# A two-layer decoder on one core: layer 1's feed-forward down projection in half-precision parts, and layer 0's weight splits, copies and one projection at other places in their queues

## The chip, the cores and the metric

The kernel runs on one core of one Trainium2 chip. The metric is the device time of one execution in microseconds (us), a median over runs. Nothing is computed on the host but a layout of the inputs.

## The reference, cut to what matters

Eight sequences of 256 tokens with 256 channels pass through two decoder layers. Each layer has a mixer, a cross attention and a feed-forward block, with a LayerNorm after every residual sum. Layer 0 has an RWKV mixer, softmax attention with 16 heads, and a mixture of 2 shared and 16 routed experts, of which 4 count for a token. Layer 1 has a Mamba-2 mixer, an mLSTM cross attention and a feed-forward block whose two weight matrices are replaced by their signs, times a mean of absolute values:

```
h   = gelu(al1 * (z @ sign(w1).T) + b1)      # 256 -> 1024
out = al2 * (h @ sign(w2).T) + b2            # 1024 -> 256, al2: one number per output channel
z   = LayerNorm(z + out)
```

The change touches the second of these lines, and the order of work in layer 0.

## The kernel before, in words

Two sequences (`s` = 0, 1) make a turn. Layer 0 runs turns 0 to 3 one after the other, in three stages each: RWKV, attention, experts ("moe"). Layer 1 runs the same eight sequences as turns 4 to 7, with their steps interleaved: `PE_ORDER`, `ACT_ORDER`, `DVE_ORDER` and `POOL_ORDER` are lists, written out, of the steps that each engine works off in order. A word such as `3.up.1.6` is layer 1's turn 3 (that is turn 7), step `up`, sequence 1, block 6 of the hidden channels. A minus sign as turn stands for work done once. Every engine is a queue: an instruction that waits for a semaphore holds all that is behind it.

Names that the steps below need:

- `carve_m`: the arena of a sequence in layer 1; its last piece is `hTb(s)`, the hidden activations h, 1024 channels by 256 tokens, in single precision. `hTh` and `gl` come with the change.
- `take`: gives a matmul its bank of PSUM and waits until the bank's last content has been read. Layer 1's `zg`, `scan`, `out`, `read`, `up` and `down` steps share the two banks of ring "b", (4, 5).
- `group`: a chain of matmuls that accumulate in one place; nearly all projections are issued from it, on line L498.
- step `up` of TensorE (`ffn_up`): 8 half-precision matmuls for two blocks of 128 hidden channels; step `up` of ScalarE: two Gelus of 128x256 (L1386) that read them. Step `down` of TensorE: 16 single-precision matmuls (`rowproj` with `w2T`); step `down` of VectorE (`ffn_out`): the residual sum (L1988) and the statistics of the last LayerNorm, `ln6`. Step `ztc` turns the normed activations for `ffn_up`; on GpSimd it adds `b2` (L2192).
- `sign_turns`, `scaled_signs`: turn the signs of `w2` and store them times `al2` in `w2T`, once.
- Layer 0's weights are kept as sums of two half-precision parts. GpSimd makes the parts at the start, in chunks of 128x512: `halves` (9 chunks, the experts' up weights), `halfd` (9, down), `halfk`, `halfv`, `halfq`, `halfo` (4 each, attention). A chunk is one L2166, one L2168, one L2170 and two L2173. It works in `half`, which is the tile `z2[1]`. After `halfv` come the `lows` of turn 0: for each pair of experts one L2144 (the lower part of the experts' activations), for which TensorE's `expert_down` waits.
- The moe stage of TensorE begins with the first `expert_up`, a turn of the last attention output (`turn_out`, L701), the output projection of sequence 1 (`out_proj(1)`: 48 matmuls, in turn 0 16 single-precision ones), and two more `expert_up`; then the first `expert_down`.
- At the seam of the layers ScalarE makes `ln_rstd` of both sequences for `ln_3` (L1096, L1098), then `arow` and `nw` (L1316, L1319), and then copies the turned inputs of layer 1 from PSUM, `load.0` and `load.1` (L1102 into `xT`).

Of the kernel before, what the change touches and what calls it, by code (L numbers as in the profile page):

```python
# [114 lines left out]
ACT_ORDER = steps("""  # L115
    -.arow -.nw 0.load.0 0.load.1 0.in.0.2 -.al.0 0.in.0.0 -.al.1 0.zg.1.2 -.tr.0.1.4 0.zg.0.2 0.conv.0.2 0.dt.0
    0.in.1.4 0.conv.0.0 -.tr.0.0.0 0.in.0.4 0.zg.1.0 0.conv.1.4 0.in.1.2 0.conv.0.4 0.zg.0.0 1.load.0 0.conv.1.2
    0.in.1.0 0.dt.1 0.decay.0.0 0.decay.0.3 0.decay.0.2 0.conv.1.0 1.dt.0 0.decay.0.1 -.tr.0.1.0 1.load.1
    -.tr.0.0.4 0.decay.1.0 1.dt.1 0.sq.0.2 0.sq.0.0 0.decay.1.3 0.rms.0 1.in.0.4 0.ln4.0 1.in.0.2 1.zg.0.0
    1.conv.0.4 0.decay.1.2 0.ztb.0 1.in.0.0 1.zg.0.2 1.conv.0.2 1.conv.0.0 0.gates.0 0.sq.1.2 2.load.0  # L120
    0.decay.1.1 1.decay.0.0 1.decay.0.1 0.sq.1.0 1.decay.0.2 1.in.1.4 0.rms.1 0.cell.0.0 1.conv.1.4 1.in.1.0
    0.ln4.1 0.nrm.0 0.read.0.0 0.cell.0.1 1.decay.0.3 1.in.1.2 1.sq.0.0 1.conv.1.0 0.ztb.1 1.zg.1.0 0.read.0.1
    1.conv.1.2 1.sq.0.2 1.rms.0 0.heads.0 0.gates.1 2.dt.0 1.zg.1.2 2.load.1 0.ln5.0 2.in.0.2 2.in.0.4
    1.decay.1.2 1.ln4.0 2.conv.0.2 2.zg.0.0 2.conv.0.4 2.in.0.0 1.decay.1.0 1.ztb.0 2.dt.1 2.zg.0.2 2.conv.0.0
    1.decay.1.3 1.gates.0 0.ztc.0 1.decay.1.1 3.load.0 1.sq.1.2 0.nrm.1 0.cell.1.1 0.up.0.6 1.sq.1.0 3.dt.0
    1.rms.1 0.read.1.1 0.cell.1.0 0.up.0.0 0.up.0.2 0.read.1.0 1.cell.0.1 1.nrm.0 2.decay.0.0 0.up.0.4 0.heads.1
    1.ln4.1 2.decay.0.2 2.in.1.4 2.in.1.2 2.zg.1.2 1.cell.0.0 0.ln5.1 2.conv.1.4 1.ztb.1 2.conv.1.2 1.read.0.0
    0.ln6.0 0.ztc.1 1.gates.1 2.in.1.0 0.up.1.0 0.up.1.4 2.decay.0.3 0.up.1.6 0.up.1.2 2.decay.0.1 1.read.0.1
# [2279 lines left out]
```

## Time and profile before

| | us |
|---|---|
| median of 3 runs | 1199.19 (1198.45 to 1211.37) |
| the profiled execution | 1202.34 |
| its span in the trace | 1200.6 |
| TensorE busy | 1129.4 (94%) |
| VectorE, ScalarE, GpSimd busy | 819.3, 687.6, 322.1 |
| mean granted TensorE clock | 0.965 of 2.4 GHz |

Times in the rows below are counted from the start of the span. 1.7 us of the profiled execution lie outside of its span. Busy time of TensorE is modelled from overlapping records, so the idle time before a row tells more than the share. Layer 0 fills the span up to about 764 us, layer 1 the rest.

### The profile page before, as it was taken

The numbers are of one execution on the slowest core, as the hardware profiler recorded it, in microseconds if no ns is written. First come the engines' busy times: TensorE is split into PE (matmuls) and PEld (weight loads), VectorE is DVE, ScalarE is ACT, GpSimd is POOL, SyncE is SP. The second block draws the span as 40 slices with busy tenths as digits, with TensorE's granted clock in tenths as the row PEclk, the third lists the DMA queues.
The fourth block names the chain that finished last, engine by engine and source line by source line (L and its number), as shares of the span: only waits on it lengthen the run. The fifth ranks groups of instructions, "written<-read, shape, count | busy, mean of one in ns | idle before, by whom it ended". The sixth has DMA issues, their size and how long they took to land.

```text
span 1200.6 us, 23661 instructions
## 1 busy us (share of the span) xinstructions
PE 1129.4 (94%) x8692; PEld 936.4 (78%) x8692; DVE 819.3 (68%) x2589; ACT 687.6 (57%) x1435; POOL 322.1 (27%) x354
## 2 busy tenths in 40 slices
PE   7999979999999999999999989899999999999996
PEld 6768858767888877888877878678788878888874
DVE  5726528884658784658783658888777868696663
ACT  4247535336655436656436657586658876958562
POOL 5699987940026100027200004200001000000000
PEclk9999989999999999999999999889978999998998
DMA  8200000100000100000101010300010100011000
GB/s 337 94 18 1 2 1 1 54 19 2 1 2 2 53 19 1 2 2 2 36 19 61 15 35 20 106 1 1 2 27 1 28 27 10 1 27 36 19 10 18
DMA packets 21393, 33.33 MB, mean 28 GB/s; under 512 B 11424, under 2 KB 12192, under 8 KB 20128
## 3 DMA queue, kind: packets, MB, share of 16 engines
q1 hardware_dynamic: 21280, 31.82, 7.8%
q8 instruction: 72, 1.18, 0.4%
q14 instruction: 41, 0.34, 0.1%
HBM read 27.62 MB, written 4.19 MB: 26 GB/s over the span
## 4 chain that ended last, share of the span: by engine, by line
PE 67%; POOL 10%; DVE 9%; ACT 8%; issue 3%; DMA 2%; SPq 1%; DVEq 0%; POOLq 0%; ACTq 0%
PE ps L498 42%; POOL wts L2166 3%; PE ps L654 3%; POOL z L2170 3%; POOL wts L2173 3%; DVE z L1625 2%; DMA wts<-in_down 2%; PE ps L671 2%; PE ps L672 2%; PE ps L646 2%; PE ps L913 1%; PE ps L644 1%; POOL z L2168 1%; PE ps L513 1%; PE ps L670 1%
## 5 line engine op out<-in xcount | busy, mean ns | idle before, releaser
L498 PE MATMUL ps<-wts,arena 128*128 128x256 f32 (+2 forms) x1008 | 199.5, 355 | 11.7 <-issue 6.0
L2144 POOL TENSOR_TENSOR pq<-pq 128x512 f16<-128x512 f32 x72 | 83.7, 1164 | 428.6 <-ACT pq L1238 428.5
L498 PE MATMUL ps<-arena,wts 128*128 128x256 f16 (+1 forms) x1344 | 185.7, 291 | 8.5 <-DVE arena L1439 6.4
L498 PEld LDWEIGHTS ps<-wts,arena 128*128 128x128 f32 (+1 forms) x1008 | 152.1, 153 | 49.0 <-issue 6.9
L498 PEld LDWEIGHTS ps<-arena,wts 128*128 128x128 f16 (+1 forms) x1344 | 150.3, 113 | 30.9 <-DVE arena L1439 6.8
L1625 DVE SCALAR_TENSOR_TENSOR z<-ps,small,z 128x256 f32<-128x256 f32 x256 | 123.9, 484 | 22.7 <-PE ps L498 5.7
L498 PE MATMUL ps<-wts,pq 128*128 128x256 f16 x864 | 107.8, 275 | 12.9 <-POOL pq L2144 9.8
L1510 DVE CUSTOM_DVE_ANT_0 pq<-ps,mb 128x128 f32<-128x128 f32 x128 | 36.8, 287 | 106.8 <-PE ps L646 106.2
L498 PEld LDWEIGHTS ps<-wts,pq 128*128 128x128 f16 x864 | 84.0, 99 | 27.1 <-POOL pq L2144 12.2
L1235 ACT ACTIVATE pq<-ps 128x512 f32<-128x512 f32 x72 | 42.8, 594 | 104.8 <-PE ps L498 104.3
L1096 ACT ACTIVATE lnv<-mv,eps 128x2 f32<-128x2 f32 (+1 forms) x48 | 14.3, 298 | 134.2 <-DVE mv L1417 134.0
L1302 ACT ACT_TABLE_LOAD x70 | 89.8, 1283 | 1.2
L1102 ACT ACTIVATE arena<-ps 128x512 f32<-128x512 f32 (+2 forms) x112 | 62.8, 581 | 45.7 <-PE ps L498 38.1
L498 PE MATMUL ps<-xT,wts 128*128 128x256 f32 x320 | 81.5, 403 | 6.5 <-ACT xT L1102 5.4
L1133 ACT ACTIVATE pq<-pq,nms 128x128 f32<-128x128 f32 x128 | 50.9, 398 | 63.2 <-DVE nms L1512 61.8
L2192 POOL TENSOR_TENSOR z<-z,wts 128x512 f32<-128x512 f32 x8 | 10.1, 1267 | 260.6 <-PE ps L513 260.6
L498 PEld LDWEIGHTS ps<-xT,wts 128*128 128x128 f32 x320 | 61.5, 201 | 16.5 <-ACT xT L1102 5.7
L1825 DVE SCALAR_TENSOR_TENSOR arena<-ps,wts,arena 128x253 f32<-128x253 f32 x144 | 66.9, 479 | 8.4 <-ACT arena L1282 4.9
L654 PE MATMUL ps<-ident,pq 128*128 128x128 f32 x384 | 66.7, 283 | 4.1 <-ACT pq L1102 3.3
L1134 ACT ACTIVATE pq<-pq,nms 128x256 f32<-128x256 f32 x128 | 63.3, 494 | 0.0
L654 PEld LDWEIGHTS ps<-ident,pq 128*128 128x128 f32 x384 | 43.2, 148 | 24.5 <-ACT pq L1102 12.4
L2166 POOL TENSOR_SCALAR wts<-wts 128x512 f32<-128x512 f32 x34 | 51.6, 1519 | 22.8 <-DMA wts<-in_down 19.8
(290 smaller groups left out, 2507.1 us busy)
## 6 DMA issues: line engine op xcount, KB each, us to landing
cT<-in_cT SPq DMA_DIRECT2D x16, 256.0 KB, 2.7
wts<-in_up SPq DMA_DIRECT2D x1, 2304.0 KB, 18.5
wts<-in_down SPq DMA_DIRECT2D x1, 2304.0 KB, 24.5
xT<-in_xT SPq DMA_DIRECT2D x8, 256.0 KB, 4.2
xin<-in_x SPq DMA_DIRECT2D x8, 256.0 KB, 2.9
xmid<-xin SPq DMA_DIRECT2D x8, 256.0 KB, 2.0
...
```

The lines of the kernel that those rows point to most:

```text
L498: ins = mm(out_, l, r, start=(n == 0), stop=(n == len(pairs) - 1))
L654: ins = nc.tensor.transpose(o[:, j * P:j * P + P], pbuf(n)[:, j * P:j * P + P], ident[:, :])
L1102: A(dst, psv(mark)[:, 0:n], ACT.Copy, scale=scale).then_inc(*act.up(outmark or mark + ("out",)))
L1133: A(pb[:, 0:P], pb[:, 0:P], ACT.Exp, scale=-1.0, bias=nm[:, 0:1]).then_inc(*act.up())
L1134: A(pb[:, P:SBLK], pb[:, P:SBLK], ACT.Exp, scale=-1.0, bias=nm[:, 1:2]).then_inc(*act.up(("E", s, h)))
L1235: A(flat(abuf(s, e)), psv(("up", s, e)), ACT.Gelu, scale=1.0 / UPS).then_inc(*act.up(("up", s, e, "out")))
L1302: nc.scalar.preload_act_table_set(name)
L1510: V_.tensor_tensor_reduce(pb[:, 0:P], src[:, 0:P], mb[:, 0:P], -1.0, FAR, ALU.add, ALU.min, nm[:, 0:1]).then_inc(*v.up())
L1625: V_.scalar_tensor_tensor(z[s][:, t, :], src[:, t * C:t * C + C], gcol, z[s][:, t, :], ALU.mult, ALU.add).then_inc(*v.up(("dn", s, e, "out ...
L1825: V_.scalar_tensor_tensor(xb[:, m, d:T], src[:, j * T:j * T + T - d], ck[:, m, k:k + 1], xb[:, m, d:T], ALU.mult, ALU.add).then_inc(*v.up( ...
L2144: G.tensor_tensor(lo, abuf(s, e), hi, ALU.subtract).then_inc(*po.up(("alo", s, e)))
L2166: G.tensor_scalar(w4, w4, UPS, None, ALU.mult).then_inc(*po.up())
```

## The change

Layer 1: `w2`'s signs are stored unscaled in half precision (`w2h`). After the two Gelus of a block, which now write a buffer `gl`, ScalarE copies the block to half precision (the upper part), and GpSimd subtracts that copy from `gl` (the lower part). `ffn_down` runs both parts through the same signs: 32 half-precision matmuls in place of 16 single-precision ones. `al2` is applied by VectorE to the result, one more instruction for each sequence. In the lists, GpSimd gets the 32 `up` steps; `3.down.0` moves behind `3.up.1.4` on TensorE, with `3.ln6.0` behind `3.up.1.4` on ScalarE, and `3.down.0` behind `3.ln5.1` and `3.ztc.1` on VectorE; the rest of TensorE's list stays. Layer 0: GpSimd makes turn 0's `lows` before `halfv`, not after it; `out_proj(1)` comes two `expert_up` later. At the seam ScalarE copies layer 1's inputs between the two `ln_3` steps, and `arow` and `nw` come later.

```diff
@@ PE_ORDER, end
-    3.cell.1.0 3.score.1.0 3.up.0.0 3.up.0.6 3.score.1.1 3.read.1.0 3.read.1.1 3.up.0.2 3.up.0.4 3.down.0
-    3.ztc.1 3.up.1.6 3.up.1.4 3.up.1.0 3.up.1.2 3.down.1""")
+    3.cell.1.0 3.score.1.0 3.up.0.0 3.up.0.6 3.score.1.1 3.read.1.0 3.read.1.1 3.up.0.2 3.up.0.4 3.ztc.1
+    3.up.1.6 3.up.1.4 3.down.0 3.up.1.0 3.up.1.2 3.down.1""")
...
         def hTb(s):
-            return carve_m(s)[5]
+            return flat(carve_m(s)[5])
+
+        def hTh(s):
+            return hTb(s).bitcast(F16).rearrange("p (i m t) -> p i m t", i=2, m=FM)
...
+        w2h = flat(w2T).bitcast(F16)[:, 0:FM * C].rearrange("p (m c) -> p m c", m=FM)
...
                     if i == 0:
                         for m in range(6, AM, 2):
                             turn_out(1, m)
+                    if i == 2:
                         out_proj(1)
...
+            def ffn_down(s):
+                for m in range(0, FM, 2):
+                    eng.wait_ge(*pe.at("hl", s, m))
+                o = take(("f2", s), ("f2", s, "out"), spot(RINGS["b"]))
+                for t in range(TT):
+                    ins = group(o[:, t * C:t * C + C], [(hTh(s)[:, i, m, t * P:t * P + P], w2h[:, m, :])
+                                                        for m in range(FM) for i in range(2)])
+                ins.then_inc(*pe.up(("f2", s)))
...
-                for s in range(NS):
-                    ln_rstd(s, "ln_3", TT)
+                ln_rstd(0, "ln_3", TT)
+                if g == TURNS - 1:
+                    act.turn = TURNS
+                    for s in range(NS):
+                        evict(("zTa", s), flat(xT[s]))
+                    act.turn = g
+                ln_rstd(1, "ln_3", TT)
...
                     for j in range(2):
-                        A(hTb(s)[:, m + j, :], psv(("f1", s, m))[:, j * T:j * T + T], ACT.Gelu,
+                        A(gl[:, m // 2, j * T:j * T + T], psv(("f1", s, m))[:, j * T:j * T + T], ACT.Gelu,
                           scale=al1[:, m + j:m + j + 1], bias=b1[:, m + j:m + j + 1]).then_inc(
                             *act.up(("f1", s, m, "out") if j else None))
+                    eng.wait_ge(*act.own())
+                    A(flat(hTh(s)[:, 0, m:m + 2, :]), gl[:, m // 2, :], ACT.Copy).then_inc(*act.up(("hh", s, m)))
...
-                                eng.wait_ge(*v.at("halfo" if g else "halfv"))
+                                eng.wait_ge(*v.at("halfo" if g else "halfk"))
...
             def ffn_out(s):
+                y = hTb(s)[:, 0:TT * C]
+                eng.wait_ge(*v.at("f2", s))
+                V_.tensor_tensor(y.rearrange("p (t c) -> p t c", t=TT), psv(("f2", s)).rearrange("p (t c) -> p t c", t=TT),
+                                 rowb(al2r, C), ALU.mult).then_inc(*v.up(("f2", s, "out")))
                 eng.wait_ge(*v.at("z5b", s))
-                eng.wait_ge(*v.at("f2", s))
-                V_.tensor_tensor(z2[s][:, :, :], psv(("f2", s)).rearrange("p (t c) -> p t c", t=TT), z2[s][:, :, :],
-                                 ALU.add).then_inc(*v.up(("f2", s, "out")))
+                eng.wait_ge(*v.own())
+                V_.tensor_tensor(flat(z2[s][:, :, :]), y, flat(z2[s][:, :, :]), ALU.add).then_inc(*v.up())
...
-                if mark == "halfq":
+                if mark == "halfv":
                     po.turn = 0
                     po.stage("low")
                     lows()
...
+                if step == "up":
+                    s, m = n
+                    eng.wait_ge(*po.at("hh", s, m))
+                    G.tensor_tensor(flat(hTh(s)[:, 1, m:m + 2, :]), gl[:, m // 2, :], flat(hTh(s)[:, 0, m:m + 2, :]),
+                                    ALU.subtract).then_inc(*po.up(("hl", s, m)))
```

The change adds lines, so L498 of before is L504 of the changed kernel, L701 is L707, L1386 is L1409, and so on. First place: TensorE at the start of turn 1's moe stage (turns 2 and 3 read alike; in turn 0 the projection has 16 matmuls). The rows of before:

```order
436 L498 MATMUL ps<-arena,wts 128x256 x12
437 L701 MATMUL ps<-ident,arena 128x128 x4
438 L498 MATMUL ps<-wts,arena 128x256 x48
439 L498 MATMUL ps<-arena,wts 128x256 x24
440 L498 MATMUL ps<-wts,pq 128x256 x12
```

And those of the changed kernel there:

```order
436 L504 MATMUL ps<-arena,wts 128x256 x12
437 L707 MATMUL ps<-ident,arena 128x128 x4
438 L504 MATMUL ps<-arena,wts 128x256 x24
439 L504 MATMUL ps<-wts,arena 128x256 x48
440 L504 MATMUL ps<-wts,pq 128x256 x12
```

The projection (x48) reads what the turn (L701, L707) leaves behind, by way of ScalarE and VectorE; the two `expert_up` (x24), which don't, now stand between them. Second place: ScalarE at the seam of the layers. Before:

```order
713 L1248 ACT_TABLE_LOAD
714 L1096 ACTIVATE lnv<-mv,eps 128x2
715 L1098 ACTIVATE rstd<-lnv 128x2
716 L1096 ACTIVATE lnv<-mv,eps 128x2
717 L1098 ACTIVATE rstd<-lnv 128x2
718 L1316 ACTIVATE wts<-wts 128x8
719 L1319 ACTIVATE wts<-wts 128x256 x4
720 L1102 ACTIVATE xT<-ps 128x512 x2
721 L1282 ACTIVATE arena<-ps,wts 128x256 x2
```

After:

```order
713 L1264 ACT_TABLE_LOAD
714 L1112 ACTIVATE lnv<-mv,eps 128x2
715 L1114 ACTIVATE rstd<-lnv 128x2
716 L1118 ACTIVATE xT<-ps 128x512 x2
717 L1112 ACTIVATE lnv<-mv,eps 128x2
718 L1114 ACTIVATE rstd<-lnv 128x2
719 L1303 ACTIVATE arena<-ps,wts 128x256 x2
720 L1337 ACTIVATE wts<-wts 128x8
```

The two copies into `xT` (L1102, L1118) no longer stand behind the second `ln_3` and the scaling of the output weights (x4). Third place: ScalarE at the very end, from the turn's last copy (`3.ztc.1`) on. Before:

```order
1249 L1102 ACTIVATE wts<-ps 128x512
1250 L1302 ACT_TABLE_LOAD
1251 L1386 ACTIVATE arena<-ps,wts 128x256 x8
1252 L1302 ACT_TABLE_LOAD
1253 L1096 ACTIVATE wts<-wts,eps 128x2
1254 L1098 ACTIVATE wts<-wts 128x2
```

After:

```order
1289 L1409 ACTIVATE wts<-ps,wts 128x256 x2
1290 L1413 ACTIVATE arena<-wts 128x512
1291 L1323 ACT_TABLE_LOAD
1292 L1112 ACTIVATE wts<-wts,eps 128x2
1293 L1114 ACTIVATE wts<-wts 128x2
1294 L1323 ACT_TABLE_LOAD
1295 L1409 ACTIVATE wts<-ps,wts 128x256 x2
1296 L1413 ACTIVATE arena<-wts 128x512
```

`3.ln6.0` (L1112, L1114), which needs the whole of `3.down.0`, now stands between the second and the third of the last four `up` steps, with a table load on either side; before, the eight Gelus were in one piece. Each block has its copy L1413.

## Rows read from the trace of the kernel before

**Rows 1.** The page: TensorE's granted clock in 40 slices, in tenths.

```profile
PEclk9999989999999999999999999889978999998998
```

**Rows 2.** Timeline: start us, us, engine, operation; GpSimd and TensorE, turn 0's moe.

```profile
147.56 7.17 PE L498 MATMUL ps<-wts,arena 128*128 128x256 f32 x32 [1.40 <-ACT arena L1102]
...
155.20 1.49 POOL L2166 TENSOR_SCALAR wts<-wts 128x512 f32<-128x512 f32 x1
...
159.92 1.49 POOL L2166 TENSOR_SCALAR wts<-wts 128x512 f32<-128x512 f32 x1
...
165.83 2.74 PE L498 MATMUL ps<-wts,pq 128*128 128x256 f16 x12 [8.48 <-POOL pq L2144]
...
215.47 3.62 PE L498 MATMUL ps<-arena,wts 128*128 128x256 f32 x16
```

**Rows 3.** Timeline of TensorE: the same stage in turns 1 to 3.

```profile
343.64 5.40 PE L498 MATMUL ps<-wts,arena 128*128 128x256 f16 x48 [1.94 <-issue]
...
351.50 1.47 PE L498 MATMUL ps<-wts,pq 128*128 128x256 f16 x12
...
398.62 3.62 PE L498 MATMUL ps<-arena,wts 128*128 128x256 f32 x16
...
525.43 6.74 PE L498 MATMUL ps<-wts,arena 128*128 128x256 f16 x45 [1.94 <-issue]
...
710.71 5.40 PE L498 MATMUL ps<-wts,arena 128*128 128x256 f16 x48 [2.17 <-issue]
```

**Rows 4.** Timeline of the seam, all engines.

```profile
771.03 7.58 PE L498 MATMUL ps<-xT,wts 128*128 128x256 f32 x24 [5.42 <-ACT xT L1102]
...
775.44 0.48 DVE L1765 TENSOR_SCALAR wts<-ident,wts 128x128 f32<-128x128 f32 x2
...
779.25 0.69 PE L994 MATMUL ps<-wts,onesq 128*128 128x128 f32 x4
```

**Rows 5.** Timeline of TensorE: one down projection, and what follows it.

```profile
1127.20 7.12 PE L498 MATMUL ps<-wts,arena 128*128 128x256 f32 x32
1134.16 0.33 PE L965 MATMUL ps<-wts,pq 128*128 128x65 f32 x2
```

**Rows 6.** Groups by line: the nearest copy on ScalarE, the nearest subtraction on GpSimd.

```profile
L1238 ACT ACTIVATE pq<-pq 128x512 f16<-128x512 f32 x72 | 45.4, 630 | 2.3
L2144 POOL TENSOR_TENSOR pq<-pq 128x512 f16<-128x512 f32 x72 | 83.7, 1164 | 428.6 <-ACT pq L1238 428.5
```

**Rows 7.** Timeline: TensorE behind a Gelu.

```profile
981.34 0.66 PE L913 MATMUL ps<-pq,arena 128*64 128x256 f32 x4 [2.40 <-ACT arena L1386]
```

**Rows 8.** Windows, layer 1: us, busy PE, PEld, DVE, ACT, POOL, then granted clock.

```profile
770.00:1200.00 430.00, 406.39 (x2620) 337.69 (x2620) 317.78 (x977) 294.49 (x614) 19.57 (x14) 0.92 0.07 19
...
1030.00:1050.00 20.00, 20.00 (x132) 16.56 (x132) 13.67 (x41) 19.68 (x43) 0.00 (x0) 1.00 0.00 1
1050.00:1070.00 20.00, 19.56 (x126) 16.63 (x127) 19.01 (x60) 11.25 (x26) 0.00 (x0) 1.00 0.12 28
```

**Rows 9.** Timeline around the sixth down projection.

```profile
1148.48 1.28 ACT L1302 ACT_TABLE_LOAD   x1
...
1148.67 7.14 PE L498 MATMUL ps<-wts,arena 128*128 128x256 f32 x32 [0.77 <-ACT arena L1386]
...
1149.77 0.30 ACT L1096 ACTIVATE lnv<-mv,eps 128x8 f32<-128x8 f32 x1
```

**Rows 10.** Timeline of the end, TensorE and VectorE.

```profile
1180.71 5.83 PE L498 MATMUL ps<-wts 128*128 128x256 f16 x32 [1.42 <-DVE wts L1981]
...
1187.69 7.14 PE L498 MATMUL ps<-wts,arena 128*128 128x256 f32 x32 [1.16 <-ACT arena L1386]
1194.95 0.69 DVE L1988 TENSOR_TENSOR z<-ps,z 128x512 f32<-128x512 f32 x1 [14.29 <-PE ps L498]
```

**Rows 11.** Timeline: VectorE beside a GpSimd instruction, turn 1's moe.

```profile
358.28 1.27 POOL L2137 TENSOR_TENSOR arena<-arena,xT 128x512 f32<-128x512 f32 x1
...
358.73 1.29 DVE L1423 TENSOR_SCALAR z<-z,mv,rstd 128x256 f32<-128x256 f32 x2 [1.10 <-ACT rstd L1098]
```

More of the change, by code:

```diff
@@ L117 @@
[L117 to L126, printed above, removed]
@@ L137 @@
[L137 to L140 removed]
+    0.in.0.2 -.arow -.al.0 0.in.0.0 -.al.1 0.zg.1.2 -.tr.0.1.4 0.zg.0.2 0.conv.0.2 0.dt.0 0.in.1.4 0.conv.0.0
@@ new lines @@
+    0.cell.0.1 1.decay.0.3 1.in.1.2 1.sq.0.0 1.conv.1.0 0.ztb.1 1.zg.1.0 0.read.0.1 1.conv.1.2 1.sq.0.2 1.rms.0
+    0.heads.0 0.gates.1 2.dt.0 1.zg.1.2 2.load.1 0.ln5.0 2.in.0.2 2.in.0.4 1.decay.1.2 1.ln4.0 2.conv.0.2
+    2.zg.0.0 2.conv.0.4 2.in.0.0 1.decay.1.0 1.ztb.0 2.dt.1 2.zg.0.2 2.conv.0.0 1.decay.1.3 1.gates.0 0.ztc.0
+    1.decay.1.1 3.load.0 1.sq.1.2 0.nrm.1 0.cell.1.1 0.up.0.6 1.sq.1.0 3.dt.0 1.rms.1 0.read.1.1 0.cell.1.0
+    0.up.0.0 0.up.0.2 0.read.1.0 1.cell.0.1 1.nrm.0 2.decay.0.0 0.up.0.4 0.heads.1 1.ln4.1 2.decay.0.2 2.in.1.4
@@ new lines @@
+    2.in.1.2 2.zg.1.2 1.cell.0.0 0.ln5.1 2.conv.1.4 1.ztb.1 2.conv.1.2 1.read.0.0 0.ln6.0 0.ztc.1 1.gates.1
+    2.in.1.0 0.up.1.0 0.up.1.4 2.decay.0.3 0.up.1.6 0.up.1.2 2.decay.0.1 1.read.0.1 2.sq.0.2 2.conv.1.0 2.zg.1.0
+    1.cell.1.1 1.heads.0 1.nrm.1 2.sq.0.0 1.ln5.0 2.rms.0 0.ln6.1 2.decay.1.0 2.ln4.0 1.read.1.1 2.decay.1.2
+    2.decay.1.3 2.ztb.0 3.in.0.0 2.decay.1.1 3.in.0.2 1.ztc.0 3.conv.0.0 1.cell.1.0 2.sq.1.2 3.in.0.4 1.up.0.2
+    1.up.0.0 3.conv.0.2 1.up.0.4 2.sq.1.0 3.conv.0.4 3.zg.0.0 3.load.1 1.up.0.6 3.dt.1 2.gates.0 3.decay.0.2
@@ new lines @@
+    3.decay.0.0 3.zg.0.2 3.in.1.2 3.decay.0.3 3.conv.1.2 3.decay.0.1 2.nrm.0 2.rms.1 3.in.1.0 3.in.1.4
+    2.cell.0.0 2.ln4.1 3.zg.1.2 3.conv.1.4 2.ztb.1 3.zg.1.0 2.read.0.0 3.conv.1.0 1.read.1.0 3.decay.1.2
+    3.decay.1.3 1.heads.1 3.sq.0.2 1.ln5.1 1.ln6.0 2.cell.0.1 2.gates.1 1.ztc.1 3.decay.1.0 3.decay.1.1 3.sq.0.0
+    3.sq.1.2 1.up.1.0 2.read.0.1 3.rms.0 1.up.1.2 2.cell.1.1 2.heads.0 2.nrm.1 3.ln4.0 2.cell.1.0 1.up.1.6
+    2.read.1.1 3.ztb.0 2.ln5.0 1.up.1.4 3.sq.1.0 2.read.1.0 2.ztc.0 3.gates.0 2.up.0.0 1.ln6.1 3.rms.1 2.up.0.4
@@ L142 @@
+    2.up.0.6 3.nrm.0 3.cell.0.0 2.up.0.2 2.heads.1 3.cell.0.1 3.ln4.1 2.ln5.1 3.read.0.0 2.ln6.0 3.ztb.1 2.ztc.1
+    3.gates.1 3.read.0.1 2.up.1.0 2.up.1.2 2.up.1.6 2.up.1.4 3.heads.0 3.ln5.0 3.cell.1.1 3.ztc.0 2.ln6.1
+    3.nrm.1 3.cell.1.0 3.up.0.0 3.up.0.6 3.read.1.0 3.read.1.1 3.up.0.2 3.up.0.4 3.heads.1 3.ln5.1 3.ztc.1
+    3.up.1.6 3.up.1.4 3.ln6.0 3.up.1.0 3.up.1.2 3.ln6.1""")
 DVE_ORDER = steps("""
@@ L1079, in _ @@
                             eng.wait_ge(*pe.reached((None, "wT", 1, cc, 0, "out")))
-                    rowproj(s, "f2", w2T, hTb(s), [("f1", s, m, "out") for m in range(0, FM, 2)], spot(RINGS["b"]), kc=FM)
+                    ffn_down(s)
             pe.turn = None
```

37 lines of the change are left out of this document (15 added, 22 removed).

## The prediction

> **What bounds the kernel now.** I read the page's busy times first: TensorE 94%, nobody else over 68%. So what counts is how much TensorE has to do, where it stands still, and at which clock it runs. The slices of granted clock [rows 1] are 9 (90% or more) in layer 0 but for the sixth, 150 to 180 us, and fall to 7 or 8 in six of the last 15, which are layer 1's. Then the waits of TensorE by stretch, from which the places below come, and there the timeline. The reader should see two things. In layer 0 TensorE stands still at one place of each turn, the start of the moe stage, 8.48 us in turn 0 [rows 2] and about 2 us in the others [rows 3]. In layer 1 it is busy 406.39 of 430 us at a mean clock of 0.92 [rows 8], with VectorE at 317.78 and ScalarE at 294.49: TensorE ends most waits, but in some stretches ScalarE (19.68 of 20 us) or VectorE (19.01 of 20) is as full, and there less TensorE work alone gives nothing.
>
> **Turn 0: lows before halfv.** GpSimd makes the weight parts in chunks of 4.72 us (155.20 to 159.92 [rows 2]); the last ended near 164.6, and only then came the lower parts for which the first `expert_down` waited until 165.83. Four chunks, 18.9 us, now come later, so the lower part can follow the first Gelu at about 147. The 8.48 us go. The wait leaves a second bill: the first 12 matmuls behind it took 2.74 us where turn 1's took 1.47 [rows 2, 3], the lower clock of 1.2 GHz after standing still. From the first `expert_down` to the next turn's first matmul turn 0 takes 215.47 - 165.83 = 49.64 us, turn 1 takes 398.62 - 351.50 = 47.12; the difference, 2.5 us, goes too. With the 1.4 us of the next edit turn 0 gets 12.4 us shorter.
>
> What is late next? The moved chunks. `halfv`, `halfq` and `halfo` start when turn 0's last low is done, some 12 us earlier than before, and take 12 x 4.72 = 57 us, from about 202 to 259. TensorE needs `halfv` for turn 1's values at about 241 on the new clock and `halfq` at about 258; they are there at 221 and 240. Margins of 17 us and more: cost nothing. The other side, that GpSimd slows VectorE in turn 1's RWKV stage, was there before (it was also splitting then), so I add nothing.
>
> **out_proj(1) two steps later.** The projection waited for the turned outputs' way over ScalarE and VectorE: 1.40 us in turn 0, 1.94, 1.94 and 2.17 in turns 1 to 3 [rows 2, 3]. The two `expert_up` that now stand ahead last 24 x 0.109 = 2.6 us (the rate: 72 matmuls from 343.64 to 351.50 [rows 3]), more than each of these waits, so the cover holds. The first `expert_down` keeps its distance to the projection, and VectorE its order. Gain of turns 1 to 3: 6.05 us. In turn 2 the lower clock took another share behind the same wait (45 matmuls in 6.74 us, where turn 1 had 48 in 5.40 [rows 3]), up to 1.7 us; I count 1.0, since turns 1 and 3 show no such dip. Layer 0 in sum: 12.4 + 6.05 + 1.0 = 19.5 us, bounds 17 to 21.
>
> **The seam.** TensorE waited 5.42 us for the copies into `xT` [rows 4]. They now come some 5.5 us earlier. But five steps on, TensorE's `al2` step (L994 at 779.25) needs VectorE's scaled diagonal, which was finished at about 776.4 (775.44 and two instructions of 0.48 [rows 4]) and stands behind the last LayerNorm of layer 0, which nothing moves. So no more than 2.9 us can pass that point. VectorE was nearly without a gap there. I take 2 us, bounds 0 and 5.4. `nw`, 1.7 us of ScalarE, lands later in its queue at no cost that I can see.
>
> **The down projections.** One took 1134.16 - 1127.20 = 6.96 us [rows 5]; 32 half-precision matmuls at 0.109 are 3.5 us. So 3.5 us each, 28 us for eight if all of it lay on the path. Against it stands a longer way from Gelu to projection: a copy on ScalarE, 0.63 us, and a subtraction on GpSimd, 1.16 us [rows 6]; with the semaphores an `up` step costs ScalarE 0.65 us more, and a projection whose last Gelu is its neighbour starts 0.65 + 1.25 us later.
>
> The first five, place by place. They give 5 x 3.5 = 17.4 us. Around the first, ScalarE has gaps: lose 0.65. Between the first and the second TensorE already waits 2.40 us behind a Gelu [rows 7], with three copies now ahead of it: lose 3 x 0.65 = 1.95. In 1007 to 1053 ScalarE has no gap (19.68 of 20 us [rows 8]) and gets four copies: lose 2.6. The third projection falls where VectorE is full (19.01 of 20 [rows 8]) and has another 0.7 us to do (as L1988 [rows 10]): lose 1. The fourth and the fifth start close behind their last Gelu: lose 0.5 and 1.65. Sum of losses 8.4, so the body gets 9 us shorter. Bounds: all of the 17.4 us kept; or each of the 20 blocks' copies and each of the five last subtractions paid in full, 20 x 0.65 + 5 x 1.25 = 19.3, which leaves plus 2.
>
> The sixth already waited for ScalarE [rows 9]. Four `up` steps stand ahead of it back to back, now 2.6 us longer, and the subtraction: it starts 3.9 us later and ends where it did. The statistics of `heads.0`, which ScalarE makes behind those steps (L1096 at 1149.77, behind a table load of 1.28 us [rows 9]), come 2.6 us later; so do the LayerNorm behind them and TensorE's `3.ztc.0`, which waits for it. Cost 2.6 us.
>
> The end, from `3.up.0.4` on. ScalarE reaches `heads.1` 1.3 us later (two copies). VectorE then does `ln5.1` without waiting for `3.down.0`, which saves it some 2.7 us; so the last four `up` steps start about 1.4 us earlier than at 1180.71 [rows 10], at 1179.3. Two of them at the lower clock, which that row shows (32 matmuls in 5.83 us), end at 1182.9; `3.down.0` ends at 1186.6. Then `3.ln6.0` stands in ScalarE's queue: VectorE's two instructions, statistics and LayerNorm variance 2.7 us, ScalarE's two 0.6, the load back to Gelu 1.3 [rows 9], two blocks with copies 3.3, the last subtraction 1.25. `3.down.1` starts at 1195.8, after more than 7 us of standstill, so partly at 1.2 GHz: 5.2 us. It ends at 1201.0, and VectorE's extra instruction makes the residual sum end at 1202.6. Before, it ended at 1194.95 + 0.69 = 1195.6 [rows 10]. Cost 7 us; with the sixth, 9.5. Bounds: 3 if the clock stays up and the detour over `ln6.0` is partly hidden, 13.
>
> The ScalarE queue is where a rule of the skill speaks. A table load took 1.28 us and the next instruction started right behind it [rows 9]. The Trainium skill, "ScalarE: Activation LUTs", section "What ACT_TABLE_LOAD costs", gives about 2.66 us for a switch, a drain included; by it the one load that is on the path at the end would cost 1.4 us more. Here the trace has no such drain, and the sum goes by the row.
>
> **VectorE beside GpSimd.** One row shows the two in each other's way: two instructions of L1423 took 1.29 us beside an addition on GpSimd [rows 11], where the same pair takes about 0.74 alone. The 32 new subtractions could do this up to 32 times, 0.6 us each, on an engine that is rarely the bound: 0 to 5 us on the path, I take 0 and leave 5 for the range. The Trainium skill, "SBUF — State Buffer", section "Who interferes with whom", says that GpSimd and a two-port VectorE instruction hold one port pair in turn, for a whole instruction; with this the row agrees.
>
> **Sum.** -19.5 - 2 - 9 + 9.5 = -21 us, against the profiled execution's 1202.3, so 1181.3; the median of the runs shown lies 3.1 us below that execution, so the predicted time is 1178.
>
> **The rivals.** First, layer 1 keeps most of its gain: engines that wait for TensorE move up with it, and ScalarE's copies fall into its gaps (430 - 294 us idle). Layer 1 then gives 17.4 - 3 in the body, the seam 3, the end costs 5: -12.4, with layer 0 -32, so 1167. For it: ScalarE has over 30% idle time. Against it: the waits at [rows 7, 9] are already ScalarE's. Second, layer 1 is bound by ScalarE's order at every `down`: body plus 2, end plus 13, seam 0, or half of the body's extra losses, which with layer 0's 19.5 gives -4.5 to -10, so 1189 to 1195. Third, slower: the clock. Less work with more standstill could put TensorE into the lower clock more often. At a mean of 0.92, 16% of layer 1's 430 us run at 1.2 GHz; each further 0.01 of mean clock is 2% more of it, half of which is lost, 4.3 us. The gain of 21 us is used up from a mean of 0.87 on; with 0.84 the time is 1178 + 34 = 1212. Single slices of layer 1 have such a mean [rows 1], the whole has not. The Trainium skill, "TensorE: Matmul & The Clock Gate", section "Part 1: The HAM clock gate", says that the throttled state is the default and that activity releases it; by this rule the change could lose clock in layer 1 and win it in turn 0, where the trace agrees [rows 2]. Fourth, layer 0's reordering does nothing because GpSimd is late for something else in turn 0 (its lows share the queue with the next turn's inputs): then only layer 1's and the seam's -1.5 and the 6 us of the other turns are left, 1192. Against it: turn 1 ran the same steps without a wait.
>
> **How the numbers follow.** My forecast, 1178 with its own range 1171 to 1186: 0.50. Layer 1 keeps its gain, 1167: 0.22. ScalarE bounds layer 1, 1192: 0.18. Turn 0 gives nothing, 1192: 0.04. The clock, 1212: 0.06. A change of 1% is 12 us, about what a measurement of this kernel can tell from none. Faster by more than that, under 1187.2: the first two and a tenth of the third, 0.74. Within 1%: the rest of the third and the fourth, 0.20. Slower by over 1%: 0.06. The range 1164 to 1191 takes in the first rival with 3 us below it, and the better half of the second.
>
> **What would show it.** In the changed profile: no wait of TensorE over 1 us in turn 0's moe, and 12 matmuls in 1.47 us right behind the first low; next turn's start near 203 instead of 215.47; the projection of sequence 1 without a wait in all turns; TensorE waiting at `al2` at the seam; eight projections of 3.5 us, the sixth starting about as late as now on its own clock; over 5 us of standstill ahead of the last one, with `ln6.0`'s statistics between two table loads. Layer 1's TensorE busy time should fall by over 20 us while its stretch gets only a few us shorter. I am wrong if turn 0 keeps a wait for GpSimd, if layer 1 gets shorter by over 10 us, or if its mean clock leaves 0.90 to 0.94.

## The result, and the profile after

The changed kernel takes 1196.95 us (median of 22 runs, 1194.87 to 1205.6), the kernel before 1199.59 us (22 runs). By the medians that is a gain of 2.6 us. The ratio over all runs is 0.9959, with a 95% interval of 0.9941 to 0.9977, which is 3 to 7 us; 21 were forecast. The profiled execution took 1197.69 us, its span 1196.0. The kernel before has single runs of up to 1211 us, which the ratios count and the medians do not, and its profiled execution took 2.8 us more than its median, so a lead read from the two profiles is that much larger at the end than one read from medians.

The page's clock row answers to [rows 1]. Layer 0 is at 9 throughout, also where it had a dip; layer 1 got worse, and its end is at 6:

```profile
PEclk9999999999999999999999999989888988988886
```

Layer 0 is as forecast. TensorE in turn 0's moe stage and at the start of turn 1, against [rows 2]: the projection has no wait, the first `expert_down` follows it at once, at the full rate, and the next turn starts at 202.72 instead of 215.47, 12.75 us earlier (the view of that row ends at 204, hence 6 of its 16 matmuls).

```profile
148.69 7.07 PE L504 MATMUL ps<-wts,arena 128*128 128x256 f32 x32
155.60 1.47 PE L504 MATMUL ps<-wts,pq 128*128 128x256 f16 x12
...
202.72 1.46 PE L504 MATMUL ps<-arena,wts 128*128 128x256 f32 x6
```

Turn 1 against [rows 3]; its projection has no wait either:

```profile
331.79 5.40 PE L504 MATMUL ps<-wts,arena 128*128 128x256 f16 x48
337.03 1.47 PE L504 MATMUL ps<-wts,pq 128*128 128x256 f16 x12
```

The seam against [rows 4], a timeline of TensorE: layer 1 starts 26.1 us earlier than before (744.91 for 771.03), and then `al2` (L1010) waits for VectorE's diagonal. Behind it the lead is 23 us.

```profile
744.91 5.35 PE L504 MATMUL ps<-xT,wts 128*128 128x256 f32 x24
...
755.44 1.22 PE L1010 MATMUL ps<-wts,onesq 128*128 128x128 f32 x4 [4.40 <-DVE wts L1790]
```

Layer 1's down projections and two waits of TensorE between them, against [rows 5, 7, 9, 10]. The first three take 3.65 us each; the two lines at 1047.33 and 1049.73 are one projection, seen in two views. The other five take 4.3 to 6.1 us, in whole or in part at the lower clock, and three of them stand right behind waits of over 3 us:

```profile
962.12 1.13 PE L920 MATMUL ps<-pq,arena 128*64 128x256 f32 x4 [3.06 <-ACT wts L1409]
1047.33 2.89 PE L504 MATMUL ps<-wts,arena 128*128 128x256 f16 x25
1049.73 1.25 PE L504 MATMUL ps<-wts,arena 128*128 128x256 f16 x10
1058.56 1.15 PE L958 MATMUL ps<-zT,cT 64*128 64x256 f32 x2 [2.66 <-DVE small L1917]
1091.45 5.96 PE L504 MATMUL ps<-wts,arena 128*128 128x256 f16 x32 [0.48 <-POOL arena L2219]
1113.88 5.01 PE L504 MATMUL ps<-wts,arena 128*128 128x256 f16 x32 [3.25 <-POOL arena L2219]
1136.62 5.32 PE L504 MATMUL ps<-wts,arena 128*128 128x256 f16 x32 [3.39 <-POOL arena L2219]
1164.11 1.09 PE L519 MATMUL ps<-ident,z 128*128 128x128 f32 x4 [9.77 <-DVE z L1448]
1170.00 4.29 PE L504 MATMUL ps<-wts,arena 128*128 128x256 f16 x32
1183.39 6.06 PE L504 MATMUL ps<-wts,arena 128*128 128x256 f16 x32 [7.19 <-POOL arena L2219]
```

The new groups, by line (busy us, mean ns of one), cost what the rows of before had said, 630 and 1164 ns [rows 6]:

```profile
L1413 ACT ACTIVATE arena<-wts 128x512 f16<-128x512 f32 x32 | 20.1, 630 | 1.0
...
L2219 POOL TENSOR_TENSOR arena<-wts,arena 128x512 f16<-128x512 f32 x32 | 37.0, 1157 | 124.1 <-ACT arena L1413 124.1
```

**Where the 23 us went.** Laying each TensorE step beside the same step of before gives the lead: 20.5 us at the end of layer 0, 22.9 behind `al2`, 22.3 at the first Gelu blocks (906), 17.8 at the first down projection, 21.3 behind it, 15.5 at the second, 15.9 at the third, 13.7, 13.3 and 12.1 at the fourth to sixth, 13.6 behind the sixth, 4.6 at the end. The first three projections give back 3.5 us each, exactly as counted; ahead of the first 4.5 are lost, and between the others more than they give.

The windows of layer 1, from its first matmul to the end of the span, say in what form (length, busy TensorE, its loads, VectorE, ScalarE, GpSimd, then the clock). Before, [rows 8], it was 429.6 us with 406.39 busy and a clock of 0.92; after:

```profile
744.90:1196.00 451.10, 395.09 (x2622) 323.65 (x2620) 334.22 (x998) 317.98 (x652) 58.75 (x48) 0.87 0.06 18
```

The eight projections lost 8 x 3.49 = 27.9 us of work at the full rate (7.14 to 3.65 each), but TensorE's busy time fell by 11.3 only. The other 16.6 us are the same matmuls running longer, at 1.2 instead of 2.4 GHz. Idle time rose from 23.2 to 56.0 us. So -27.9 + 16.6 + 32.8 = +21.5, the length's growth. That it is the clock and not other work shows when each stretch of busy time is multiplied by the clock granted in it: layer 1's sum is 374.5 us in the kernel before and 347.7 in the changed kernel, 26.8 less, near the 27.9. The time in which TensorE was busy at the lower clock went from 64 to 95 us.

### The profile page after: what moved, and what is told of

Read it like the earlier page. It is cut to its first block, busy times and chain, and to the rows that moved or that the text cites. A ratio compares the mean times of both kernels' runs of the same rounds, so it can differ in the third digit from the quotient of the medians.

```text
span 1196.0 us, 23763 instructions
## 1 busy us (share of the span) xinstructions
PE 1112.9 (93%) x8692; PEld 920.4 (77%) x8692; DVE 838.5 (70%) x2597; ACT 710.1 (59%) x1469; POOL 361.2 (30%) x386
## 4 chain that ended last, share of the span: by engine, by line
PE 68%; DVE 17%; ACT 10%; issue 3%; POOL 1%; DMA 0%; DVEq 0%; POOLq 0%; SPq 0%; ACTq 0%
PE ps L504 41%; PE ps L660 4%; PE ps L678 2%; PE ps L677 2%; ACT L1323 2%; PE ps L652 2%; DVE z L1650 2%; PE ps L650 2%; PE ps L676 2%; ACT wts L1409 1%; DVE arena L1849 1%; PE ps L616 1%; PE ps L707 1%; PE ps L519 1%; PE ps L920 1%
## 5 line engine op out<-in xcount | busy, mean ns | idle before, releaser
L2171 POOL TENSOR_TENSOR pq<-pq 128x512 f16<-128x512 f32 x72 | 83.8, 1164 | 406.6 <-ACT pq L1254 406.4
L504 PE MATMUL ps<-arena,wts 128*128 128x256 f16 (+1 forms) x1344 | 184.6, 290 | 8.8 <-DVE arena L1464 6.5
L504 PE MATMUL ps<-wts,arena 128*128 128x256 f16 (+2 forms) x1008 | 176.7, 335 | 16.2 <-POOL arena L2219 14.3
L504 PEld LDWEIGHTS ps<-arena,wts 128*128 128x128 f16 (+1 forms) x1344 | 149.5, 113 | 30.7 <-DVE arena L1464 6.9
L504 PEld LDWEIGHTS ps<-wts,arena 128*128 128x128 f16 (+1 forms) x1008 | 131.2, 132 | 52.6 <-POOL arena L2219 15.4
L1650 DVE SCALAR_TENSOR_TENSOR z<-ps,small,z 128x256 f32<-128x256 f32 x256 | 123.9, 484 | 22.9 <-PE ps L504 6.0
L504 PE MATMUL ps<-wts,pq 128*128 128x256 f16 x864 | 106.4, 273 | 4.4 <-DVE z L1650 1.7
L504 PEld LDWEIGHTS ps<-wts,pq 128*128 128x128 f16 x864 | 83.4, 98 | 17.8 <-POOL pq L2171 3.4
L1112 ACT ACTIVATE lnv<-mv,eps 128x2 f32<-128x2 f32 (+1 forms) x48 | 14.3, 298 | 130.2 <-DVE mv L1442 130.1
L1118 ACT ACTIVATE arena<-ps 128x512 f32<-128x512 f32 (+2 forms) x112 | 62.7, 581 | 45.9 <-PE ps L504 38.4
L504 PE MATMUL ps<-xT,wts 128*128 128x256 f32 x320 | 82.7, 407 | 0.0
L2219 POOL TENSOR_TENSOR arena<-wts,arena 128x512 f16<-128x512 f32 x32 | 37.0, 1157 | 124.1 <-ACT arena L1413 124.1
L504 PEld LDWEIGHTS ps<-xT,wts 128*128 128x128 f32 x320 | 62.7, 204 | 9.4 <-issue 0.7
L660 PEld LDWEIGHTS ps<-ident,pq 128*128 128x128 f32 x384 | 43.2, 148 | 24.5 <-ACT pq L1118 12.4
```

Source lines behind the costliest of these rows:

```text
L504: ins = mm(out_, l, r, start=(n == 0), stop=(n == len(pairs) - 1))
L660: ins = nc.tensor.transpose(o[:, j * P:j * P + P], pbuf(n)[:, j * P:j * P + P], ident[:, :])
L1118: A(dst, psv(mark)[:, 0:n], ACT.Copy, scale=scale).then_inc(*act.up(outmark or mark + ("out",)))
L1650: V_.scalar_tensor_tensor(z[s][:, t, :], src[:, t * C:t * C + C], gcol, z[s][:, t, :], ALU.mult, ALU.add).then_inc(*v.up(("dn", s, e, "out ...
L2171: G.tensor_tensor(lo, abuf(s, e), hi, ALU.subtract).then_inc(*po.up(("alo", s, e)))
L2219: G.tensor_tensor(flat(hTh(s)[:, 1, m:m + 2, :]), gl[:, m // 2, :], flat(hTh(s)[:, 0, m:m + 2, :]), ALU.subtract).then_inc(*po.up(("hl", s ...
```

## The experiments

Times are medians, each set beside runs of the kernel before on the same chip (1199.4 to 1200.2 on the three chips used).

| run | us | ratio to before (95%) |
|---|---|---|
| layer0_only | 1180.65 | 0.9843 (0.9821 to 0.9865) |
| layer1_only | 1217.46 | 1.0143 (1.0114 to 1.0172) |
| sub_unread | 1200.81 | 0.9993 (0.9962 to 1.0024) |
| no_sub | 1200.33 | 0.9983 (0.9952 to 1.0013) |
| half_no_queue | 1178.29 | 0.9780 (0.9724 to 0.9836) |
| full_with_queue | 1198.51 | 0.9972 (0.9939 to 1.0005) |
| end_order | 1190.81 | 0.9884 (0.9827 to 0.9941) |
| one_product | 1180.67 | 0.9803 (0.9735 to 0.9871) |
| fill_waits | 1194.94 | 0.9935 (0.9908 to 0.9963) |
| copy_on_gpsimd | 1189.32 | 0.9895 (0.9856 to 0.9934) |
| last_half | 1182.09 | 0.9828 (0.9781 to 0.9875) |
| last_half_fill | 1180.45 | 0.9820 (0.9782 to 0.9859) |
| full_with_copies | 1194.40 | 0.9955 (0.9938 to 0.9972) |
| full_with_subs | 1188.80 | 0.9891 (0.9857 to 0.9926) |
| no_seam | 1181.92 | 0.9856 (0.9824 to 0.9889) |
| three_half | 1181.50 | 0.9846 (0.9813 to 0.9878) |

**Which part.** `layer0_only` takes the edits of layer 0 and the seam alone (here without the lists and a wait of VectorE that goes with them), `layer1_only` the rest alone:

```diff
-                if mark == "halfq":
+                if mark == "halfv":
...
+                    if i == 2:
                         out_proj(1)
...
+                if g == TURNS - 1:
+                    act.turn = TURNS
+                    for s in range(NS):
+                        evict(("zTa", s), flat(xT[s]))
```

> The kernel before with the edits of layer 0 and of the seam alone; layer 1's down projections, their queues and the order of the end as before. The changed kernel's trace reaches layer 1's first projections 22.9 us earlier than before and the end only 4.6 us earlier. If all that was given back belongs to the down projection's change (theory A), these 22 to 23 us stay: 1176 to 1179 us. If the edits of layer 0 and the seam themselves upset layer 1 (theory B: its steps meet the clock and VectorE at other moments), part of it goes here too: 1183 or more, and a mean clock of layer 1 below 0.92.

> The kernel before with layer 1's down projection, its copies and subtractions and the order of its end alone. Theory A (the loss belongs to the down projection's change, whatever layer 0 does): slower than before by what the changed kernel gave back, 16 to 19 us, so 1215 to 1219 us, with a mean clock of layer 1 of about 0.87. My prediction's terms would give the body -9 and the end +9.5: 1200. Theory B: 1200 to 1208.

19.6 us faster and 17.2 us slower: together -2.3, against the changed kernel's -2.6. The parts add up, and the loss belongs to the down projection's change, as theory A said; 1180.65 itself lies between the ranges of A and B, but layer 1's clock is 0.92 as before, where B wanted less. Layer 0's edits alone are the better kernel, and no run with the down projection in two half-precision products, both queues included, came within 8 us of it.

**What of the subtraction.** Both multiply the upper half twice and leave out the lower; in `sub_unread` VectorE waits for the unread subtractions before it takes the result, and `no_sub` drops GpSimd's `up` steps:

```diff
-                    eng.wait_ge(*pe.at("hl", s, m))
+                    eng.wait_ge(*pe.at("hh", s, m))
...
-[(hTh(s)[:, i, m, t * P:t * P + P], w2h[:, m, :])
+[(hTh(s)[:, 0, m, t * P:t * P + P], w2h[:, m, :])
```

> The changed kernel, but TensorE waits for ScalarE's copy only and multiplies the upper half twice (the lower half is made and not used, so the down projection is inexact). GpSimd's 32 subtractions run as before. The way from Gelu to projection is 1.25 us shorter; what GpSimd does to VectorE stays. If the length of the way is the cost (theory C), eight projections start up to 1.25 us earlier and the standstills before them shrink: 1197 - 8 to 10 = 1187 to 1189, less if the clock comes back with it. If VectorE's stalls beside GpSimd are the cost (theory D), little changes: 1193 to 1197, and the casts of L1859 still take up to 1.1 us.

> As the run before, and GpSimd's 32 subtractions left out altogether (the upper half is multiplied twice, so the down projection is inexact). Its difference to the run before is what the subtractions do to VectorE: 6.8 us of longer casts and additions in the changed kernel's trace. Theory D (stalls beside GpSimd): another 5 to 8 us faster than the run before. Theory C (length of the way): within 2 us of it. If neither matters and the copies on ScalarE are the cost (theory E), both runs stay above 1192.

Theories C and D missed. E, which said only that both stay above 1192, is met, but no theory had what came: both are 3 to 4 us slower than the changed kernel, though each waits for less. Over layer 1 TensorE is idle 2 to 3 us less than in the changed kernel and busy 5.9 us longer with the same matmuls. The fifth projection of `sub_unread` starts 4.3 us earlier than in the changed kernel (1109.63), with 0.77 us of wait for 3.25, and the sixth 1.2 us later (1137.82). Between them lie these windows (TensorE busy is the first number after the comma, its clock the third from the end):

```profile
1120.00:1125.00 5.00, 5.00 (x26) 5.00 (x24) 1.51 (x3) 0.60 (x1) 1.27 (x1) 0.50 0.16 56
1125.00:1130.00 5.00, 5.00 (x25) 4.34 (x26) 2.70 (x15) 2.67 (x6) 0.00 (x0) 0.50 0.00 0
1130.00:1135.00 5.00, 5.00 (x26) 3.91 (x25) 2.08 (x20) 3.80 (x8) 2.31 (x2) 0.50 0.00 2
```

Fifteen microseconds without a gap, all at half the clock; the changed kernel has 1.00, 0.69 and 0.97 in the same three windows. So what the shorter waits gave, and more, went into the clock. Why the clock fell here and not there, the runs do not show.

**The pair that settles it.** Starting from `layer0_only`, only the projections, or only the queues' additions, are changed. `half_no_queue`, as an edit of the changed kernel (with the end's order of before and no `up` steps on GpSimd):

```diff
-A(gl[:, m // 2, j * T:j * T + T], psv(("f1", s, m))
+A(hTh(s)[:, 0, m + j, :], psv(("f1", s, m))
...
-A(flat(hTh(s)[:, 0, m:m + 2, :]), gl[:, m // 2, :], ACT.Copy).then_inc(*act.up(("hh", s, m)))
```

> Layer 0 and the order of the end as in the run with layer 0's edits alone (1180.65), and half-precision down projections without anything added to the queues: the Gelu writes half precision, the 32 matmuls take it twice, ScalarE's copy and GpSimd's subtraction are left out (so the down projection is inexact). Theory E (ScalarE's 32 copies lengthen every way to a projection): with the copies gone the 8 x 3.5 us come through but for the neighbours' waits, 1155 to 1163. Theory F (less work for TensorE only makes it wait for others, and its clock falls while it does, whatever the queues carry): 1168 to 1180, mean clock of layer 1 under 0.90.

`full_with_queue`, against `layer0_only` (VectorE also waits for the last subtraction before the residual sum; copy and subtraction take 1.9 us, the projection beside them 7.1, so this wait is over by then):

```diff
+A(flat(glh[:, 0, m:m + 2, :]), flat(hTb(s)[:, m:m + 2, :]), ACT.Copy).then_inc(*act.up(("hh", s, m)))
...
+G.tensor_tensor(flat(glh[:, 1, m:m + 2, :]), flat(hTb(s)[:, m:m + 2, :]), flat(glh[:, 0, m:m + 2, :]),
+                ALU.subtract).then_inc(*po.up(("hl", s, m)))
```

> The other half of the pair: the full-precision down projections of before, with layer 0's edits, and beside them the 32 copies on ScalarE and 32 subtractions on GpSimd of the changed kernel, whose result nobody reads. Against 1180.65: theory E wants most of the loss here, 16 to 25 us more, 1197 to 1205. Theory F wants little, since TensorE's longer projections cover the queues and hold its clock: 1182 to 1190, clock of layer 1 near 0.92.

Halving the projections without the copies and subtractions gives 2.4 us; these additions without the halving cost 17.9. Both theories were right in part: F for the gain, E for the cost. One thing is not kept apart: `half_no_queue` still has VectorE's multiplication by `al2` (8 x 0.67 = 5.4 us in all), which `layer0_only` lacks; `three_half` below lacks it too. The windows of layer 1 in `layer0_only`, `full_with_queue` and `half_no_queue`:

```profile
744.30:1178.80 434.50, 405.61 (x2622) 337.22 (x2620) 321.80 (x990) 295.65 (x618) 21.33 (x16) 0.92 0.07 19
```

```profile
744.00:1201.10 457.10, 422.13 (x2622) 348.14 (x2620) 329.44 (x990) 315.39 (x650) 58.50 (x48) 0.89 0.06 18
```

```profile
744.40:1176.30 431.90, 390.30 (x2622) 322.27 (x2620) 327.03 (x998) 295.54 (x618) 21.20 (x16) 0.89 0.07 19
```

In the second TensorE has the same matmuls as in the first and is busy 16.5 us longer: that is the lower clock alone (busy time multiplied by its clock is 374.4 and 374.5 us). The profiled execution took 1202.95, and the median lies 4.4 below. Its idle time grew by 6.1. In the third 27.9 us of work are gone, 12.6 come back as clock and 12.7 as idle time. The idle time moved to the next thing TensorE needs, the turned LayerNorm of the other sequence: at `3.ztc.1` it waits 5.27 us for VectorE's L1442, where `layer0_only` waits 2.68.

`one_product` goes one step further, 16 half-precision matmuls of 1.9 us in all:

```diff
-                                                        for m in range(FM) for i in range(2)])
+                                                        for m in range(FM)])
```

> As the run with half precision and no queue, but each product once: 16 matmuls of half precision for a down projection (1.75 us instead of 3.5), the lower half of the activations left out. Theory E, TensorE on the path there: up to 8 x 1.75 = 14 us less than that run. Theory F: within 3 us of it or slower, with a still lower clock.

Theory F: 14 us less work, 2.4 us slower. The wait at `3.ztc.1` is 7.01 us, the clock of layer 1 0.86.

**Copies or subtractions.** Each half of `full_with_queue` by itself (the subtraction then takes another half-precision operand of the same size):

> Full-precision projections, layer 0's edits, and of the additions only ScalarE's 32 copies, which nobody reads. The run with copies and subtractions took 1198.5, the one with neither 1180.65. If ScalarE's copies delay TensorE's Gelu inputs and make the gaps behind which the clock falls: 1192 to 1198. If the subtractions' hold on VectorE does it: 1181 to 1186.

> The counterpart: of the additions only GpSimd's 32 subtractions of the same size, started behind each Gelu block, on data that nobody needs. If the copies are the cause: 1181 to 1184, with the longer casts on VectorE still in the trace (some 7 us in sum). If VectorE's stalls are: 1190 or more.

Copies +13.8, subtractions +8.2 (four runs, 1183.47 to 1192.45), both +17.9. Neither theory had room for both. The copies come with longer waits (1.96 us for 1.31 behind the Gelus of `3.down.0`, 3.06 for 2.41 at the cell outputs), the subtractions with none longer on TensorE, but with VectorE stalled: the cast of four rows (L1855 in the changed kernel) takes 477 ns instead of 281 on average. In their profiled executions TensorE is busy 8.7 and 10.5 us longer for the same matmuls.

**ScalarE relieved.** `copy_on_gpsimd`, from `end_order` below:

```diff
-A(flat(hTh(s)[:, 0, m:m + 2, :]), gl[:, m // 2, :], ACT.Copy).then_inc(*act.up(("hh", s, m)))
...
+G.tensor_copy(flat(hTh(s)[:, 0, m:m + 2, :]), gl[:, m // 2, :]).then_inc(*po.up())
```

> The run with the old order of the end (1190.81), but the copy to half precision made by GpSimd ahead of its subtraction instead of by ScalarE. ScalarE's queue is that of before again; the way from Gelu to projection is longer by 0.5 to 1 us, and GpSimd is busy beside VectorE twice as long. If ScalarE's 20 us of copies are the cost (theory E): toward the 1178 of the run without copies and subtractions, 1180 to 1186. If the length of the way and the standstill it makes are the cost: 1191 to 1198.

1189.32, 1.5 less than 1190.81: between the two. The fifth projection starts 6.5 us earlier (1105.52 for 1112.04); the last three wait 4.98, 4.10 and 4.70 us for GpSimd instead of 3.47, 3.85 and 3.37, and that takes it back.

**The end, and filled waits.** `end_order` has the lists of before for the last steps; `fill_waits` adds to it:

```diff
+                if pe.turn >= TURNS + 2:
+                    busy(o, 16)
                 for m in range(0, FM, 2):
                     eng.wait_ge(*pe.at("hl", s, m))
```

> The changed kernel with the order of the end of before on TensorE, ScalarE and VectorE (3.down.0 ahead of 3.ztc.1, 3.ln6.0 ahead of the last four Gelu blocks). The changed kernel lost 9 us from 3.up.0.4 on. If that is the new order (the detour over ln6.0 between two table loads, which my sum has with 7 us), it comes back: 1187 to 1191. If the late queues are the cause and the order is not, 1194 to 1199.

> The run with the old order of the end (1190.81), and in five of TensorE's waits 16 matmuls on constants that nobody reads (some 2.6 us each): ahead of the last four down projections, which waited 3.25, 3.47, 3.85 and 3.37 us, and ahead of the last turned LayerNorm, which waited 3.41. They only fill standstill. Theory G (the standstill is what lowers the clock, and the clock is the larger part of the loss): the clock of the last 80 us rises from about 0.86 to over 0.93, the projections take 3.5 us instead of 4.9 to 5.3, and the time falls by 4 to 9 us, 1182 to 1187. Rival (ScalarE's chain bounds this stretch, so a faster TensorE only waits longer): within 2 us of 1190.8, with longer waits.

The order of the end cost 6.1 us (1196.95 - 1190.81). The filling, 16 matmuls of 2.8 us ahead of each of the last four projections and of the last turned LayerNorm, brought the projections to 3.65 us:

```profile
1117.12 3.66 PE L504 MATMUL ps<-wts,arena 128*128 128x256 f16 x32
...
1142.47 3.65 PE L504 MATMUL ps<-wts,arena 128*128 128x256 f16 x32 [0.71 <-POOL arena L2221]
```

and yet the kernel took 4.1 us more. Theory G missed, and so did its rival, which had waits get longer and the time stay within 2 us. The clock of the last 80 us, forecast to rise to over 0.93, is 0.87 where `end_order` has 0.84: the low clock moved to the matmuls between the fillings. The same matmuls behind the fifth projection, in `end_order` and in `fill_waits`:

```profile
1124.51 0.39 PE L973 MATMUL ps<-wts,pq 128*128 128x65 f32 x2
```

```profile
1131.50 0.63 PE L973 MATMUL ps<-wts,pq 128*128 128x65 f32 x2
```

From the fifth projection's end to the filling ahead of the sixth the mean clock is 0.72, and 0.88 over the same matmuls in `end_order`. Of the profiled 6.5 us, 4.3 were there by the fourth projection, ahead of any filling (1093.99 for 1089.70), and its runs spread (1191.14 to 1196.49). So this run shows neither that the clock is worth nothing here nor that another engine bounds the stretch.

**Small ones.** `no_seam` puts ScalarE's order at the seam back:

> The run with layer 0's edits (1180.65) without its seam edit: the copies into xT, nw and the loads stand in ScalarE's queue as before. My sum has the seam with -2 us, bounds 0 and 5.4, and the shifts in the changed kernel's trace give 2.3: so 1182 to 1184. If the seam's gain is gone later in layer 1 anyway: 1180 to 1181.

1.3 us, inside the spread. `last_half`, `last_half_fill` and `three_half` use one half-precision product for one or three of `layer0_only`'s projections:

> Layer 0's edits alone (1180.65), with full-precision down projections except the very last one, which takes one product in half precision: the Gelu of these four blocks writes half precision, the weights are copied to half precision by GpSimd long before. Nothing follows that projection on TensorE, so what it gets shorter, 7.14 to 1.9 us, should reach the end whole and cost no clock: 1175 to 1176. If also there the gain is given back, 1179 or more.

> As the run before, and 15 matmuls on constants (2.5 us) in the 2.7 us wait ahead of the last turned LayerNorm. Theory G: the last four Gelu blocks' matmuls (32 in 5.8 us at the lower clock) then run in 3.5 to 4.5 us, 1 to 2 us less than the run before. Rival: no difference, or slower by up to 0.5 us.

> The run with only the last projection in one half-precision product (1182.09), and the first and the third as well, which stand where TensorE is full and at the full clock on both sides. Nothing is added to ScalarE's queue. If work taken out there comes through: 10 us less than 1180 to 1182, 1170 to 1172. If TensorE only meets the next wait sooner and its clock falls behind it: 1176 to 1182.

None beats `layer0_only` beyond the spread. `three_half` adds nothing to ScalarE or VectorE, only four casts to GpSimd once, and takes 3 x 5.2 = 15.7 us of work away; TensorE is busy 6.2 us less and idle 5.1 us more than in `layer0_only`. This is the pair's finding without the multiplication by `al2`.

The medians of the other two hide what happened at the end. From the start of the seventh projection to the end of the span `layer0_only` takes 32.2 us, `last_half` 27.1, `last_half_fill` 24.9. The 5.2 us of the shortened projection come through there, where nothing on TensorE follows it, and filling the wait gives 2.2 more, as theory G had said of this run: the four Gelu blocks' matmuls, 5.96 us in one piece in `last_half`, run at the full clock.

```profile
1165.40 1.92 PE L502 MATMUL ps<-wts 128*128 128x256 f16 x16 [1.42 <-DVE wts L1994]
1167.65 1.94 PE L502 MATMUL ps<-wts 128*128 128x256 f16 x16 [0.33 <-ACT arena L1399]
```

Both lost as much or more far ahead. `last_half_fill` is 0.3 us behind `layer0_only` at the third projection and 6.9 at the fourth, 3.9 of it before the one edit in that stretch (four casts of `w2h` on GpSimd) had begun, in matmuls at half the clock. Whether a repeat would have this dip is not shown.

The profile of `last_half`, at 1187.28 the highest of its four runs, has one more such dip: the same wait of 2.41 us at the same matmuls, first in `layer0_only`, then in `last_half`, whose steps are the same up to there:

```profile
959.50 0.66 PE L914 MATMUL ps<-pq,arena 128*64 128x256 f32 x4 [2.41 <-ACT arena L1392]
```

```profile
960.96 1.13 PE L918 MATMUL ps<-pq,arena 128*64 128x256 f32 x4 [2.41 <-ACT arena L1399]
```

The full clock behind the one wait, half of it behind the other; from 958.5 to 968.5 the mean is 0.58.

## Why the prediction was wrong

- **Layer 0**, -19.5: the trace has 20.5, in turn 0 12.75 for 12.4. Right, with its steps: the wait, the second bill behind it, the projection's cover. (Turn 2's 45 matmuls in 6.74 us are a row cut off by its window; whole it is 48 in 7.07, and the 1.7 us worked out from it were right.)
- **The seam**, -2: 2.4 in the lead's steps, with the wait at `al2` that was named. Right in the trace; `no_seam` has 1.3 by medians, inside the spread. Layer 0 and seam together give 19.6 by medians (`layer0_only`), where the sum had 21.5.
- **The body**, -9 in the first five projections and +2.6 at the sixth: this is the step that failed. From 22.3 to 13.6 of lead is +8.7, not -6.4. The gain of 3.5 us for each projection was right as a piece of work; the losses were mis-sized, 8.4 for five and 6.1 for the sixth (its gain of 3.5 given up, and 2.6) where 29.6 were measured for the six (6 x 3.49 + 8.7). I had charged each place the copy's 0.65 and the subtraction's 1.25 and nothing for what follows a wait. Ahead of the first, priced at 0.65, 4.5 were lost. Between the first and the second projection, priced at 1.95, 5.7 were lost: a wait of 3.06 for 2.40, and then the matmuls at half the clock (1.13 us for 0.66). Behind the third, priced at 1, 6.5: the work removed let TensorE run into VectorE's `small` (2.66), and the clock fell again.
- **The end**, +7: 8.95 in the trace. The standstill of 7.19 ahead of the last projection, `ln6.0` between two loads and the lower clock are there. I had not seen the wait of 9.77 for the last LayerNorm, which opens up because `3.down.0` no longer stands in front of it (3.41 in `end_order`, where it does); `end_order` puts the order's part at 6.1.
- **VectorE beside GpSimd**, 0 with a bound of 5: too low. Beside full-precision projections the subtractions alone cost 8.2 us (four runs that spread over 9). Beside the half-precision ones, taking them out gained nothing (`no_sub` 1200.33, `sub_unread` 1200.81).
- **The rivals.** The third, the clock, was nearest: it said that the gain is used up from a mean clock of 0.87 on. The mean is 0.87, and the time is 2.6 us under before. That the numbers meet is partly luck, as the lower clock is 16.6 us of the loss and idle time 32.8, which the rival did not price. I gave it 0.06, because [rows 8] have the whole at 0.92, and because I took the clock as a property of the layer; the same layer ran at 0.92 to 0.86 in these runs, as its queues changed. The second rival named ScalarE's order, and its time, 1192, is with the fourth's the nearest, but it had 2 us for the body where 8.7 were lost, and left the clock alone.
- **The signs.** The prediction called itself wrong if layer 1's mean clock left 0.90 to 0.94, and it is 0.87. TensorE's busy time in layer 1 was to fall by over 20 us and fell by 11.3.

The Trainium skill, "TensorE: Matmul & The Clock Gate", section "Part 1: The HAM clock gate", says that the number of slow matmuls before the clock rises varies from run to run of one kernel. The ten runs of `full_with_queue`, whose mean granted clock goes from 0.957 to 0.966, fit that.

What stays open: what exactly tips the clock. Waits of the same length did and did not, and in `last_half` TensorE is busy without a gap from 1067.5 to 1082.5 at a mean of 0.60. The runs show the price, not the rule. That the copies raise it by making waits longer is argued from the rows; no run held the clock fixed through layer 1, and filling kept it up at single places only.
